# Layer 0 of a graph kernel: gathering rows by sorted edge numbers in place of spreading and scattering them

### Which function is being tuned?

```python
# layer 0
agg = segment_sum(x[dst], src); deg = segment_sum(1, src)
x = layernorm(x + relu(concat([x, agg / (deg + 1e-6)]) @ W + b))
# layer 1: graph attention
loop_attr = segment_sum(edge_attr, dst) / max(count(dst), 1)
s = leaky_relu((x @ W_l + b_l)[src] + (x @ W_r + b_r)[dst] + [edge_attr, loop_attr] @ W_e)
alpha = softmax of (s . att) over the edges of one dst
x = layernorm(x + segment_sum((x @ W_l + b_l)[src] * alpha, dst) + bias)
```

### What does the change do?

Layer 0 no longer spreads, scatters and reads back rows. For each edge it forms one number, `(src + 1) * 4096 + dst`. It finds each edge's place in the order of source buckets as before (counts and ranks by matmul, now in chunks over five parts of 45, 86, 98, 98 and 98 tiles), and moves the number there with matmuls: the place's low seven bits give a one-hot matrix `low` of 128 columns (made on ScalarE and already multiplied by the number; for 13 of 109 groups of tiles on VectorE), its high bits a one-hot `high` of up to 96 columns (VectorE), and TensorE adds up `low^T high` over the tiles of the part. The result is decoded into a row index (`dst`) and a source. GpSimd then gathers rows of `x` from the input by 416 indirect DMAs of 128 rows into a ring of 16 groups of four on the chip. The one-hots of `src` for the sums are now made four at a time by one VectorE instruction. The sums of `edge_attr` stay in 113 blocks; the sums by `src` are now in 134 blocks, and both follow a new order of steps, which has 0.6 to 1.05 blocks of `edge_attr` in a step up to step 74 and 1.9 after it.

```diff
+        self.sizes = (45, 86, 98, 98, 98)
+        self.NP = NP = len(self.sizes)
+        assert sum(self.sizes) == g.T and max(self.sizes) == PART
+        NT, TE = g.NT, g.TE
+        self.first_tile = [sum(self.sizes[:p]) for p in range(NP)]
+        self.T2 = [-(-n * TE // (P * U)) * U for n in self.sizes]
+        self.K2 = [n + NT - 1 for n in self.T2]
+        assert all(n * TE >> 7 < t and t <= T2MAX and k % U == 0 for n, t, k in zip(self.sizes, self.T2, self.K2))
+        self.row0 = [sum(self.T2[:p]) for p in range(NP + 1)]
...
+    def by_vector(self, n):
+
+        p, i = self.groups[n]
+        return p == 0 and i % 2 == 0 or p == 1 and i % 3 == 2
...
+        rank_at = (None, 0, 10, 30, 52)
+        perm_at = (None, 2, 14, 34, 56)
+        perm_to = (None, 9, 28, 51, 74)
...
+                due += 0.6 if 14 <= j <= 28 else 1.05 if j < 75 else 1.9
+                while due >= 1 and attr < NB + 1:
+                    put(j, "attr", attr)
+                    attr, due = attr + 1, due - 1
...
-            def load_rows(q):
-                if q % G2 == 0:
-                    scattered(sp, ready[q // G2])
-                    sp.wait_ge(cleared, 16 * NP)
-                    sp.wait_ge(pairs_ready, q // G2 + 1)
-                if q >= B2:
-                    sp.wait_ge(src_summed, q - B2 + 1)
-                tile = numbers(nc, sp, m.tile2_i, q, 1, NP * T2 - U)[0]
-                sp.dma_start(row_in[q % B2][:], m.sorted_rows[:, bass.ds(tile, U), :]).then_inc(row_back[q % B2], 16)
...
-            for j in range(NB):
-                pool.wait_ge(placed, min((j * U + U - 1) // CR, NP - 1) + 1)
-                pool.wait_ge(row_copied, j + 1)
-                pool.wait_ge(meta_ready, j + 1)
-                for u in range(min(U, SLOTS - j * U)):
+            for j in range(G):
+                if j * U in plan.row0:
+                    pool.wait_ge(idx_ready, plan.row0.index(j * U) + 1)
+                if j >= RING_G:
+                    pool.wait_ge(src_summed, plan.last_pair(j - RING_G) + 1)
+                for u in range(U):
                     k = j * U + u
                     pool.indirect_dma_start(
-                        out=m.sorted_rows.rearrange("p k w -> (p k) w"),
-                        out_offset=bass.IndirectOffsetOnAxis(ap=m.place_idx[:, k:k + 1], axis=0),
-                        in_=row[j % B][:, u, :], in_offset=None,
-                        bounds_check=limit, oob_is_err=False).then_inc(row_out[j % B], 16)
-            scattered(pool, NB)
+                        out=rows[:, k % (RING_G * U), 0:P], out_offset=None, in_=a["x"],
+                        in_offset=bass.IndirectOffsetOnAxis(ap=row_idx[:, k:k + 1], axis=0)).then_inc(
+                        row_in[j % RING_G], 16)
...
-            def copy_turned(j):
-                act.wait_ge(turned, j + 1)
-                if j >= 2:
-                    act.wait_ge(spread_done, j - 1)
-                act.copy(onehot_t[j % 2][:], ps_t[:, 0:U * TE].rearrange("p (u e) -> p u e", u=U)).then_inc(
-                    turned_copied, 1)
...
+            def make_low(n):
+
+                p, tiles = plan.group(n)
+                act.wait_ge(place_ready, p + 1)
+                act.wait_ge(value_ready, min(p + 1, 2))
+                done = plan.low_tiles(n)
+                if done:
+                    act.wait_ge(low_ready, done)
+                for u, t in enumerate(tiles):
+                    act.activation(apart_l[:, u, :], m.column[0:TE, :], ACT.Abs, bias=low_f[:, p % 2, t:t + 1],
+                                   scale=-1.0).then_inc(apart_l_ready, 1)
+                act.wait_ge(apart_l_ready, done + len(tiles))
+                if n >= LB:
+                    act.wait_ge(permuted, n - LB + 1)
+                for u, t in enumerate(tiles):
+                    t += plan.first_tile[p]
+                    act.activation(low[n % LB][:, u, :], apart_l[:, u, :], ACT.Relu, bias=value[:, t:t + 1],
+                                   scale=minus_value[:, t:t + 1]).then_inc(low_ready, 1)
...
-                    act.copy(row[j % B][0:TE, :, 0:P], ps_x[0:TE, :].rearrange("p (u d) -> p u d", u=U)).then_inc(
-                        row_copied, 1)
...
+            def find_buckets(cols, bank):
+
+                out = bucket_t[:, cols]
+                step.inc(dve.tensor_copy(out, bank[0:TE, cols]))
+                copied = step.n
+                step.inc(dve.tensor_scalar(value[:, cols], bank[0:TE, cols], 1.0, 4096.0, ALU.add, ALU.mult))
+                dve.wait_ge(dve_sem, copied)
+                link(dve.tensor_scalar(out, out, 7, None, ALU.arith_shift_right))
+
+            def find_values(cols, bank):
+
+                out = value[:, cols]
+                link(dve.tensor_tensor(out, out, bank[0:TE, cols], ALU.add))
+                link(dve.tensor_scalar(minus_value[:, cols], out, -1.0, None, ALU.mult))
+                dve.sem_inc(value_ready, 1)
...
+            def make_high(n):
+
+                p, tiles = plan.group(n)
+                w, T2 = len(tiles), plan.T2[p]
+                cols = slice(tiles[0], tiles[0] + w)
+                out = high[n % LB][:, 0:w, 0:T2]
+                if n >= LB:
+                    dve.wait_ge(permuted, n - LB + 1)
+                marks = dve.scalar_tensor_tensor(out, repeat(iota_k[0:TE, 0:T2], 1, w), 0.0,
+                                                 repeat(high_f[:, p % 2, cols], 2, T2), ALU.add, ALU.is_equal)
+                if not plan.by_vector(n):
+                    marks.then_inc(high_ready, 1)
+                    return
+                step.inc(marks)
+                marked = step.n
+                dve.scalar_tensor_tensor(low[n % LB][:, 0:w, :], repeat(m.column[0:TE, :], 1, w), 0.0,
+                                         repeat(low_f[:, p % 2, cols], 2, P), ALU.add, ALU.is_equal).then_inc(low_v_ready, 1)
+                dve.wait_ge(dve_sem, marked)
+                first = plan.first_tile[p] + tiles[0]
+                dve.tensor_tensor(out, out, repeat(value[:, first:first + w], 2, T2), ALU.mult).then_inc(high_ready, 1)
...
+            def decode(p):
+
+                T2 = plan.T2[p]
+                dve.wait_ge(permuted, plan.group0[p + 1])
+                link(dve.tensor_copy(edge_i[:, 0:T2], ps_v[:, 0:T2]))
+                dve.sem_inc(decoded, 1)
+                dve.tensor_scalar(row_idx[:, plan.row0[p]:plan.row0[p + 1]], edge_i[:, 0:T2], 4095, None,
+                                  ALU.bitwise_and).then_inc(idx_ready, 1)
+                link(dve.tensor_scalar(src2_i[:, 0:T2], edge_i[:, 0:T2], 12, None, ALU.arith_shift_right))
...
-                for u in range(U):
-                    k = q * U + u
-                    src = row_in[q % B2][:, bass.ds(offsets[q][u], 1), P + 1]
-                    dve.scalar_tensor_tensor(onehot_s[q % RINGS][:, u, :], m.column[:], m.bucket2[:, k:k + 1],
-                                             src.broadcast_to([P, P]), ALU.add, ALU.is_equal).then_inc(onehot_s_ready, 1)
-
-            offsets = {}
+                p, _ = plan.part_of_pairs(q)
+                dve.wait_ge(loc_ready, p + 1)
+                if q >= LB:
+                    dve.wait_ge(src_summed, q - LB + 1)
+                dve.scalar_tensor_tensor(onehot_s[q % LB][:], repeat(m.column[:], 1, U), 0.0,
+                                         repeat(loc[:, q * U:(q + 1) * U], 2, P), ALU.add, ALU.is_equal).then_inc(
+                    onehot_s_ready, 1)
...
+            def permute(n):
+
+                p, tiles = plan.group(n)
+                if plan.by_vector(n):
+                    pe.wait_ge(low_v_ready, plan.low_groups(n + 1))
+                else:
+                    pe.wait_ge(low_ready, plan.low_tiles(n + 1))
+                pe.wait_ge(high_ready, n + 1)
+                if n == plan.group0[p]:
+                    pe.wait_ge(value_ready, min(p + 1, 2))
+                    if p:
+                        pe.wait_ge(decoded, p)
+                T2 = plan.T2[p]
+                for u, t in enumerate(tiles):
+                    mm = pe.matmul(ps_v[:, 0:T2], low[n % LB][:, u, :], high[n % LB][:, u, 0:T2], start=(t == 0),
+                                   stop=(t == plan.sizes[p] - 1), skip_group_check=True)
+                mm.then_inc(permuted, 1)
...
-                    for u in range(U):
-                        mm = pe.matmul(ps_x[0:TE, u * P:(u + 1) * P], onehot_t[j % 2][:, u, :],
-                                       m.x[:, bass.ds(nodes_of[j][u], 1), :], start=True, stop=True)
-                    mm.then_inc(spread_done, 1)
```

More of the change, by code:

```diff
@@ L94, in numbers, with window_places @@
     return values
+def window_places(nc, values):
+    return [nc.s_assert_within(v, 0, U - 1, skip_runtime_bounds_check_because="a block's buckets are at most U - 1 apart")
+            for v in values]
 def passes(engine, count, body):
@@ L177, in layer0 @@
     NB = -(-SLOTS // U)
[L178 to L181, removed]
+    AB, OB, LB = 4, 3, 3
```

(82 more changed lines are left out.)

1000 lines of the change are left out of this document (492 added, 508 removed).

### What did one profiled run look like?

One profiled execution on the slowest core, in us unless ns is written; L12 is line 12 of the kernel. 1 busy time (PEld: TensorE's weight loads), 2 busy tenths in 40 slices (PEclk: granted clock), 3 DMA queues, 4 the chain that ended last, 5 costly groups with the idle time before them and its releaser, 6 DMA issues. The chain is left out here.

```text
span 1467.7 us, 33207 instructions
## 1 busy us (share of the span) xinstructions
PE 1146.6 (78%) x8755; PEld 1030.0 (70%) x8755; DVE 1013.7 (69%) x2378; ACT 829.0 (56%) x2251; POOL 938.1 (64%) x933
## 2 busy tenths in 40 slices
PE   5876768877888878866897888888788788788860
PEld 3866657867877777766665787877777778777740
DVE  6342246656655676656646888888988988889866
ACT  4765535544554545537345865666656666666515
POOL 1777777776775777750007677777777777777404
PEclk9998879999999999999998999999999999999995
DMA  3333255545543545535111333333333333333101
GB/s 97 117 113 94 86 156 164 160 142 153 162 149 121 167 145 168 177 126 154 43 46 53 108 99 94 99 102 97 96 95 97 100 99 101 101 96 96 41 1 44
DMA packets 175960, 159.98 MB, mean 109 GB/s; under 512 B 22966, under 2 KB 143658, under 8 KB 175784
## 3 DMA queue, kind: packets, MB, share of 16 engines
q1 hardware_dynamic: 147048, 100.32, 23.7%
q0 software_dynamic: 28736, 57.55, 13.1%
HBM read 126.14 MB, written 33.92 MB: 109 GB/s over the span
## 5 line engine op out<-in xcount | busy, mean ns | idle before, releaser
L401 POOL DMA_INDIRECT sorted_rows<-row,place_idx x449 | 457.1, 1018 | 189.6 <-issue 166.8
L1260 POOL DMA_INDIRECT xl<-xl_rows,src_idx x429 | 437.9, 1021 | 145.7 <-issue 127.7
L485 ACT COPY row<-ps_x 125x512 f32<-125x512 f32 x113 | 66.1, 585 | 259.5 <-PE ps_x L877 239.8
L1538 PE MATMUL ps_cs<-w_e,attr_t 128*125 128x128 f32 x904 | 184.7, 288 | 0.0
L1539 PE MATMUL ps_cs<-src_sum,onehot_ct 128*125 x904 | 183.9, 287 | 0.0
L680 DVE SCALAR_TENSOR_TENSOR onehot_s<-column,pair_bucket,row_in 128x128 f32<-128x128 f32 x488 | 138.8, 346 | 25.6 <-DMA row_in<-sorted_rows 13.4
L877 PE MATMUL ps_x<-x_nodes,onehot_t 128*125 x904 | 129.6, 289 | 28.6 <-issue 28.4
L1273 ACT ACTIVATE apart<-column,dst_lo 125x128 f32<-125x128 f32 x452 | 144.2, 394 | 7.0 <-PEq L965 7.0
L1538 PEld LDWEIGHTS ps_cs<-w_e,attr_t 128*125 128x125 f32 x904 | 146.4, 203 | 0.0
L877 PEld LDWEIGHTS ps_x<-x_nodes,onehot_t 128*125 128x125 f32 x904 | 115.7, 198 | 43.5 <-issue 43.4
L1539 PEld LDWEIGHTS ps_cs<-src_sum,onehot_ct 128*125 128x125 f32 x904 | 145.8, 202 | 0.0
(11 more groups left out here) (333 smaller groups left out, 2289.9 us busy)
## 6 DMA issues: line engine op xcount, KB each, us to landing
row_in<-sorted_rows SPq DMA_DIRECT2D x135, 264.0 KB
attr<-in_ea SPq DMA_DIRECT2D x452, 62.5 KB
attr_c<-in_ea SPq DMA_DIRECT2D x452, 62.5 KB
sorted_rows<-row,place_idx POOLq DMA_INDIRECT x449
xl<-xl_rows,src_idx POOLq DMA_INDIRECT x449, 3.3
xl_rows<-x_nodes SPq DMA_DIRECT2D x5, 320.0 KB, 2.5
out<-x SPq DMA_DIRECT2D x4, 320.0 KB
sorted_rows<-x SPq DMA_DIRECT2D x5, 66.0 KB, 2.0
```

Of the source, the lines that this page charges most:

```text
L401: pool.indirect_dma_start(out=m.sorted_rows.rearrange("p k w -> (p k) w"), out_offset=bass.IndirectOffsetOnAxis(ap=m.place_idx[:, k:k + 1] ...
L1260: pool.indirect_dma_start(out=xl[off % RING][:, u, :], out_offset=None, in_=m.xl_rows, in_offset=bass.IndirectOffsetOnAxis(ap=m.src_idx[:, ...
L1538: pe.matmul(out, attr_t[off % 2][:, u, :], m.w_e[:], start=True, stop=False)
```

### How fast was the old version?

| | |
|---|---|
| time, median of 3 runs | 1472.8 us (1467.37 to 1474.04) |
| span of the profiled execution | 1467.7 us |
| PE / PEld busy | 1146.6 us (78%) / 1030.0 us (70%) |
| DVE / ACT / POOL busy | 1013.7 us (69%) / 829.0 us (56%) / 938.1 us (64%) |
| DMA moved | 159.98 MB |

### Faster or slower?

The edit cost 7.1% of the run time.

| kernel | median us | ratio to the kernel before, 95% interval |
|---|---|---|
| before | 1470.38 (1467.37 to 1474.04, 4 runs) | |
| after | 1578.63 (1568.38 to 1580.75, 4 runs) | 1.0709 [1.0673, 1.0745] |

What follows compares the result with a forecast made beforehand. TensorE, with its waits in the order of steps, was taken to set layer 0's pace. Some 95 us saved, against perhaps 15 for the later first gather, became 708 to 636 us: 1472.8 - 72, about 1400 us, range 1350 to 1448.

Steps and rivals of the forecast that it cites:

- 80 us of work taken off TensorE are worth 95 us of time: Layer 0: about 80 us less TensorE work saves some 95 us of time, at 83% busy.
- two sums in a row share a window: Layer 0 after step 75: two `edge_attr` blocks in a row share one PSUM window, waiting for VectorE's addition; no size given.
- TensorE loses 80 us of work: Layer 0: spread matmuls and turns, together 198 us, go; at most 119 us of permuting matmuls come.
- at most 119: Layer 0, TensorE: 425 tiles of permuting matmuls, two records each at 0.140 us, take at most 119 us.
- the ranking is equal: Layer 0, TensorE's work: the ranking was taken as equal before and after, with no cost added.
- ScalarE gains 239 us of one-hots: Layer 0, ScalarE: 373 tiles of `low`, two activations each at 0.32 us, add 239 us.
- the strongest way to the other side: Layer 0 up to step 75: permuting chain holds every step, giving about 1490 us; slower by over 0.5% had chance 0.11.
- the first gather comes some 15 us later than the first scatter did: Start of layer 0: the first gather waits for a whole permuted part, perhaps 15 us later than the first scatter.
- GpSimd isn't what ends the stage: End of layer 0: GpSimd had finished at 651 us, the last sum by source at 708, so GpSimd doesn't end it.
- the rest is unchanged: After layer 0: the remaining kernel keeps its time; only layer 0 shortens, from 708 to near 636 us.

### Why was the prediction wrong?

I forecast 1400 us, 5% faster; the change took 1578.6 us, 7.1% slower. The main cause is that TensorE waits for VectorE to empty a PSUM window (the accumulator memory into which a block of sums goes) before it can use it again. TensorE waited 113.8 us for the window of the sums by source, against 43.6 in the kernel before. Only 8 us of that growth lies between two sums by source in a row (39.6 us against 31.6). The other 62 lie where VectorE comes late: its program adds a block only at the next block of the same kind, and the new order of steps puts ranking, permuting one-hots and other one-hots ahead of that addition (74.1 us against 12.0).

The runs bear this out. With VectorE adding each block at the next block of either kind, and nothing else changed, the changed kernel fell from 1578.6 to 1535.7 us. With an `edge_attr` sum put between two sums by source, and nothing else, it fell to 1542.7. With the early addition and the two windows given out in turn to all sums it fell to 1488.9 us; the same edit took only 20 us off the kernel before (to 1450.5). So about 70 of the 108 us lost are this round trip of sum, addition and clearing. How these 70 divide between the late addition and the missing second window was not tested in the kernel before; that most of them are the late addition is read from the waits.

The other 38 us have no single owner. Moving a third of the permuting one-hots from ScalarE to VectorE in the last three of the five parts, on top of the windows, took the time down by 42 us to 1446.8, level with the kernel before with its windows in turn. Spreading the ranking over more steps took 12 us off in the same place, which is not clear of noise. On the kernel as changed the move of one-hots gave only about 1%, since the window wait covered it.

The steps of the prediction, one by one:

- That 80 us of work taken off TensorE are worth 95 us of time, since it stays 83% busy. This is the step that failed. I divided by the busy share of the kernel before, as if the waits would shrink with the work. They belong to the order of work on both engines, which the diff rewrote. In layer 0 TensorE was idle 232 us against 157, where the step takes the idle time to fall by 15; between 160 and 560 us it was busy 289 of 400 us (72%), against 325 (81%). I had seen that two sums in a row share a window, but only for the sums of `edge_attr` after step 75, and gave it no price. Those were no loss: TensorE's whole wait for additions of `edge_attr` was 26.9 us against 36.4 before. The loss was at the sums by source, and when VectorE gets to their additions I didn't ask.
- That TensorE loses 80 us of work. Far too large. At like clocks (0.94) TensorE was busy 535 us in layer 0 of the changed form with windows in turn and a third of the one-hots moved off ScalarE, and 560 us in the kernel before with windows in turn: 25 us less, not 80. The prices came from rows of single groups, which overlap in time: all of TensorE's rows in layer 0 of the kernel before add up to 668 us, and it is busy 551. In the kernel as changed it was busy 36 us more than before, 587 against 551, with its clock at 0.87 in place of 0.95, and a record of the sums by source took 0.171 us in place of 0.140. The permuting took 140.2 us, where I had said at most 119.
- That the ranking is equal. Its matmuls are (61 us in both kernels), its waits are not: TensorE stood 29 us before them against 6. Spreading the ranking over more steps gave 24 us on the changed kernel.
- That ScalarE gains 239 us of one-hots. They took 273 (118.8 + 153.9), because the second stage took 0.413 us an activation and not 0.32; it differs from the first in its function and in reading its scale from memory as well as its bias.
- That the strongest way to the other side is the permuting chain holding every step, for 1490 us. The chain was a real cost, but second in rank: TensorE waited 25.9 us for ScalarE in it, and 43.3 once the windows were in turn. That the kernel took 1488.9 us then is partly chance, for it still waited 36 us for additions.
- That the first gather comes some 15 us later than the first scatter did. It came at 39.1 us, the first scatter at 39.9. (The 95 and the 15 leave 80 us, while the forecast takes off 72; the 8 us between are named nowhere.)
- That GpSimd isn't what ends the stage. Right. With half of the gathers left out the kernel took 1586.1 us.
- That the rest is unchanged. Right: 757.9 us after layer 0 against 759.7.

The clock was in no term. In the kernel after, a pair of sums behind waits of 2.6 and 1.0 us ran at 1.92 us each at a granted clock of 0.57, and one 5 us later, also behind a wait of 1.05 us, at 1.08 at a clock of 1.00. The Trainium skill ("TensorE: Matmul & The Clock Gate", the section "HAM oscillation — how this bites in real kernels") describes a kernel whose short bursts of matmuls are each followed by a wait, and whose clock falls at every one. The trace here fits that: the granted clock is 0.79 between 160 and 560 us, and 0.92 in the same stretch once the windows and ScalarE's chain were mended. The three forms of the change below have the same 3557 matmul records in layer 0: as changed, with windows in turn, and with a third of the one-hots moved as well.

```profile
0.00:819.00 819.00, 587.02 (x3557) 497.79 (x3557) 409.40 (x770) 489.44 (x1322) 425.60 (x437) 0.87 0.26 73
```

```profile
0.00:729.30 729.30, 562.57 (x3557) 481.01 (x3557) 409.51 (x770) 489.45 (x1322) 432.21 (x437) 0.90 0.29 82
```

```profile
0.00:688.60 688.60, 535.06 (x3557) 453.95 (x3557) 433.72 (x818) 421.72 (x1130) 440.22 (x437) 0.94 0.31 86
```

TensorE's busy time falls by 24 and then 28 us for the same matmuls as the clock rises. So, as an estimate, some 50 of the 130 us that the two edits gave came back through the clock, and a wait can cost more than its own length. What the low clock costs by itself stays open: with 1051 added matmuls to fill the waits the clock rose to 0.87 between 160 and 560 us and the time was 1587.6 us, the filler's own work hiding whatever it gave.

What the change was worth in itself: with windows in turn in both, the changed form takes 1488.9 us against 1450.5 as it stands, and 1428.8 with three more edits to its schedule (the move of one-hots off ScalarE, the ranking spread and an earlier start of the `edge_attr` sums). That is 22 us, or 1.5%, under the kernel before with its one edit. It is no even comparison, since the kernel before got no edits to its schedule beyond the windows.

### What carries over to other kernels?

When a diff replaces the order in which in-order engines do their work, don't scale the old waits. List each accumulator window, and ask two things: how far apart its uses now lie, and what the engine that empties it has to do in its own program before it gets there. A use right behind another cost about 1.0 us each time here (39 times); a late emptying cost about 2 us on average and up to 5.7 (36 times), and it can't be read off TensorE's program alone. Giving two windows in turn to all sums, and emptying each at the next sum, costs no memory. Mend the first wait before judging the second: the move of one-hots off ScalarE was worth about 15 us before the window was mended and 42 us after.

### What did the runs show of the hardware?

- Matmuls of zeros that start a sum of their own, written to columns 128 to 255 of a PSUM bank, go with a kernel whose sum in columns 0 to 95 of the same bank comes out wrong: its gathers landed after 9.0 us, where they land after 2.9 with such matmuls in a bank in which nothing is accumulated. The Trainium skill ("PSUM — Partial Sum Buffer", "The four PSUM rules") says that the first matmul of a sum clears the written marks of the whole bank, whichever columns it writes. The run fits that; the permuted numbers themselves were not recorded.
- The gathers of that run moved the same amount in all (27.3 MB) but landed after a median of 9.0 us in place of 2.8. Between 160 and 560 us the software queue's packets took 72.2% of the DMA engines' time in place of 13.2%, for 13.1 MB in place of 15.0. With most numbers lost, many gathers would have read the same few rows; the row numbers were not recorded, so that this is why stays an inference.

The software queue between 160 and 560 us, in that run and then in the kernel after:

```profile
q0 software_dynamic: 6407, 13.13, 72.2%
```

```profile
q0 software_dynamic: 7333, 15.03, 13.2%
```
